# Four graph layers on one core: DVE operands kept in PSUM, feed-forward normalisation moved to ACT

**Profiler page.** How to read it: one execution, slowest core, us unless ns; L and a number is a source line. 1 busy time by engine, 2 the same in 40 slices (tenths; PEclk the granted TensorE clock), 3 DMA queues, 4 the chain that set the end, 5 groups by cost and what they waited for, 6 DMA issues and landing times. The chain is left out here.

```text
span 7045.1 us, 93572 instructions
## 1 busy us (share of the span) xinstructions
PE 4514.6 (64%) x17989; PEld 2656.6 (38%) x17989; DVE 4722.2 (67%) x13978; ACT 2606.9 (37%) x5243; POOL 4499.4 (64%) x4820
## 2 busy tenths in 40 slices
PE   4566653444488788755888878888866656655530
PEld 1133322333355455433444433333334444443320
DVE  6788876677544456697777769999963334445568
ACT  2244442343333333476333333333322323322237
POOL 1166666777677777633777744444457777777766
PEclk7588886777799899899999989999987778889985
DMA  3333334444477788798223222222246678889989
GB/s 116 129 99 92 98 86 143 138 133 135 120 200 196 210 255 268 249 368 318 79 80 81 81 64 76 75 75 76 75 125 199 196 225 266 269 259 311 317 292 339
DMA packets 900525, 1217.67 MB, mean 173 GB/s; under 512 B 125383, under 2 KB 532122, under 8 KB 900294
## 3 DMA queue, kind: packets, MB, share of 16 engines
q1 hardware_dynamic: 774130, 968.42, 43.9%
q0 software_dynamic: 122304, 245.49, 11.5%
q10 hardware_dynamic: 3910, 1.98, 0.1%
HBM read 789.45 MB, written 426.51 MB: 173 GB/s over the span
## 5 line engine op out<-in xcount | busy, mean ns | idle before, releaser
L1036 POOL DMA_INDIRECT pair<-sage_y,at_pair x588 | 620.1, 1055 | 200.4 <-issue 171.0
L597 POOL DMA_INDIRECT sorted<-sort_cargo,sort_place x392 | 388.9, 992 | 216.4 <-issue 114.6
L1036 POOL DMA_INDIRECT pair<-conv_y,at_pair x392 | 424.5, 1083 | 134.1 <-issue 103.4
L1028 POOL DMA_INDIRECT sage_rows<-pair,at_other x392 | 396.3, 1011 | 131.7 <-issue 117.7
L1128 PE MATMUL sage_p_m<-sage_ut,all_w 128*128 128x512 f32 x588 | 377.4, 729 | 153.4 <-DVE sage_ot L1243 150.1
L1965 ACT ACTIVATE ffn_hidden<-ffn_p_h,vec 128x512 f32<-128x512 f32 x392 | 269.4, 687 | 508.6 <-PE ffn_p_h L1931 508.6
L1931 PE MATMUL ffn_p_h<-ffn_xt,Wf 128*128 128x512 f32 x784 | 419.4, 640 | 0.9 <-ACT ffn_xt L1958 0.9
L1940 PE MATMUL ffn_p_f<-ffn_hidden,Wf 128*128 128x512 f32 x784 | 418.5, 626 | 0.0
L1834 POOL TENSOR_TENSOR ffn_shifted<-ffn_mv,eps 128x4 f32<-128x4 f32 x294 | 59.1, 201 | 552.4 <-DVE ffn_mv L1865 552.4
L1159 ACT ACTIVATE sage_ut<-sage_p_t 128x512 f32<-128x512 f32 x294 | 175.8, 598 | 610.8 <-PE sage_p_t L1114 596.9
L530 PE MATMUL sort_look<-sort_base,sort_oh_turned 128*128 128x391 f32 x784 | 355.8, 583 | 9.6 <-DVE sort_junk L483 9.6
(11 more groups left out here) (318 smaller groups left out, 14558.2 us busy)
## 6 DMA issues: line engine op xcount, KB each, us to landing
sage_a<-pair SPq DMA_DIRECT2D x196, 512.0 KB
pair<-sage_yo SPq DMA_DIRECT2D x294, 256.0 KB
pair<-layer_zeros SPq DMA_DIRECT2D x98, 512.0 KB
pair<-conv_yo SPq DMA_DIRECT2D x196, 256.0 KB
conv_a<-pair SPq DMA_DIRECT2D x98, 512.0 KB
value_a<-pair SPq DMA_DIRECT2D x98, 512.0 KB
last_a<-pair SPq DMA_DIRECT2D x98, 512.0 KB
sage_same<-same SPq DMA_DIRECT2D x147, 256.0 KB
```

The lines of the kernel that those rows point to most:

```text
L597: pool.indirect_dma_start(out=k.sorted_dram[w][:, :], out_offset=bass.IndirectOffsetOnAxis(ap=place[w][:, s, j:j + 1], axis=0), in_=cargo[ ...
L1028: pool.indirect_dma_start(out=rows[:, b % 4, j * W:(j + 1) * W], out_offset=None, in_=source[0:NPAD, :], in_offset=bass.IndirectOffsetOnAx ...
L1036: pool.indirect_dma_start(out=halves, out_offset=bass.IndirectOffsetOnAxis(ap=k.at_pair[:, t:t + 1], axis=0), in_=y[:, b % 4, j * D:(j + 1 ...
```

**Old kernel.**

| | before |
|---|---|
| median of 3 runs | 7053.62 us |
| time of the profiled execution | 7046.85 us |
| its span in the profile | 7045.1 us |
| PE busy | 4514.6 us (64%) |
| DVE busy | 4722.2 us (67%) |
| ACT busy | 2606.9 us (37%) |
| POOL busy | 4499.4 us (64%) |
| the 3136 indirect DMAs of attentions and layers, busy on POOL | 3237.7 us, mean 1.032 us |
| sum of their idle time before them, "issue" (about 0.30 us each) | about 940 us |

**Computes.**

```python
x = _layernorm(x + _L0_gnn_ref(x, edge_index, node_vec, W, att))      # attention over edges, grouped by source
x = _layernorm(x + _L1_gnn_ref(x, edge_index, edge_weight1, ...))     # two gated layers
x = _layernorm(x + _L2_gnn_ref(x, edge_index, Wq, Wk, Wv, Wo, ...))   # attention with maximum, then feed-forward
x = _layernorm(x + _L3_gnn_ref(x, ..., src, dst))                     # three layers with the mean of neighbours
# L0: alpha = exp(leaky(al[row] + ar[col])) * pos[col]
#     out = segment_sum(alpha / rowsum[row] * h[col], row)
# L1, twice: relu(x @ fc1 + segment_sum(w * x[src], dst) @ conv + (x @ fc2) * (x @ fc3))
# L2: scores = q[row].k[col] / 4; exp(scores - smax[col]); out = segment_sum(v[row] * alpha, col)
#     x1 = layernorm(x + out @ Wo); layernorm(x1 + gelu(x1 @ Wf1 + bf1) @ Wf2 + bf2)
# L3, thrice: h @ Ws.T + (segment_sum(h[src], dst) / deg) @ Wn.T + b
```

**Change tried.** In `layer0`, `layer2` and the five layers several intermediate results are written back into the PSUM bank that they were computed from, so that the next DVE operation reads one operand from PSUM and one from SBUF where it read two from SBUF. In `layer2` two copies by ACT go, the two turned inputs share one bank and are turned and copied one after the other. In `sage0` the copy of the messages by ACT goes. In `ffn` DVE no longer normalises the input and the output: ACT does, from an offset and a scale, in pieces of 128 columns between the pieces of the Gelu, and the lags of the stages are larger.

```diff
+        p_alpha, p_msg = p_nv, p_h
+        osum = ps("osum", [P, 2, 512])
+        h_ready = sem("h_ready")
...
+            def keep_h(b, s, turn):
+                act.wait_ge(h_done, b + 1)
+                if later(b, 1):
+                    act.wait_ge(msg_done, b)
+                act.copy(h[:, :], p_h[:, :]).then_inc(h_ready, 1)
...
                 dve.wait_ge(nv_done, b + 1)
-                if later(b, 1):
-                    dve.wait_ge(asum_done, b)
-                    dve.wait_ge(msg_done, b)
-                dve.tensor_tensor(alpha[:, :], ex[:, :], p_nv[:, :], ALU.mult).then_inc(alpha_done, 1)
+                dve.tensor_tensor(p_alpha[:, :], ex[:, :], p_nv[:, :], ALU.mult).then_inc(alpha_done, 1)
                 dve.wait_ge(alpha_done, b + 1)
-                dve.wait_ge(h_done, b + 1)
-                if later(b, 1):
-                    dve.wait_ge(osum_done, b)
-                dve.tensor_tensor(msg[:, :], alpha[:, :], p_h[:, :], ALU.mult).then_inc(msg_done, 1)
+                dve.wait_ge(h_ready, b + 1)
+                dve.tensor_tensor(p_msg[:, :], p_alpha[:, :], h[:, :], ALU.mult).then_inc(msg_done, 1)
                 dve.wait_ge(lines_in[s], turn * 16 + 16)
                 if later(b):
                     dve.wait_ge(inv_done, b - 1)
-                dve.tensor_tensor_scan(asum[:, s % 2, :], same[:, s, :], alpha[:, :], 0.0 if not later(b, 1) else asum[:, 1 - s % 2, BLK - 1:BLK],
+                dve.tensor_tensor_scan(asum[:, s % 2, :], same[:, s, :], p_alpha[:, :], 0.0 if not later(b, 1) else asum[:, 1 - s % 2, BLK - 1:BLK],
                                        ALU.mult, ALU.add).then_inc(asum_done, 1)
                 dve.wait_ge(msg_done, b + 1)
                 if later(b):
                     dve.wait_ge(out_done, b - 1)
-                dve.tensor_tensor_scan(osum[:, s % 2, :], same[:, s, :], msg[:, :], 0.0 if not later(b, 1) else osum[:, 1 - s % 2, BLK - 1:BLK],
+                dve.tensor_tensor_scan(osum[:, s % 2, :], same[:, s, :], p_msg[:, :], 0.0 if not later(b, 1) else osum[:, 1 - s % 2, BLK - 1:BLK],
                                        ALU.mult, ALU.add).then_inc(osum_done, 1)
...
-        msg, total = sb("msg", [P, 2, BLK]), sb("total", [P, 2, BLK])
...
+        total = ps("p_total", [P, 2, 512]) if mean else sb("total", [P, 2, BLK])
...
             def keep_msg(b, s, turn):
                 act.wait_ge(e_turned, b + 1)
-                if later(b):
-                    act.wait_ge(total_done, b - 1)
-                act.activation(msg[:, s % 2, :], p_x[:, s % 2, :], ACT.Relu if relu else ACT.Identity).then_inc(msg_done, 1)
+                act.activation(p_x[:, s % 2, :], p_x[:, s % 2, :], ACT.Relu).then_inc(msg_done, 1)
...
             def weigh(b, s, turn):
                 dve.wait_ge(e_turned, b + 1)
                 dve.wait_ge(lines_in[s], turn * 32 + 32)
-                if later(b):
-                    dve.wait_ge(total_done, b - 1)
                 if relu:
-                    dve.scalar_tensor_tensor(msg[:, s % 2, :], p_x[:, s % 2, :], 0.0, scale[:, s, :], ALU.max, ALU.mult).then_inc(msg_done, 1)
+                    dve.scalar_tensor_tensor(p_x[:, s % 2, :], p_x[:, s % 2, :], 0.0, scale[:, s, :], ALU.max, ALU.mult).then_inc(msg_done, 1)
                 else:
-                    dve.tensor_tensor(msg[:, s % 2, :], p_x[:, s % 2, :], scale[:, s, :], ALU.mult).then_inc(msg_done, 1)
+                    dve.tensor_tensor(p_x[:, s % 2, :], p_x[:, s % 2, :], scale[:, s, :], ALU.mult).then_inc(msg_done, 1)
 
             def add_up(b, s, turn):
                 first = isinstance(b, int) and b == 0
-                dve.wait_ge(msg_done, b + 1)
+                dve.wait_ge(e_turned if mean and not relu else msg_done, b + 1)
                 dve.wait_ge(lines_in[s], turn * 32 + 32)
                 if later(b, 1):
                     dve.wait_ge(total_done, b)
                 if later(b):
                     dve.wait_ge(avg_done if mean else e_multiplied, b - 1)
-                dve.tensor_tensor_scan(total[:, s % 2, :], same[:, s, :], msg[:, s % 2, :], 0.0 if first else total[:, 1 - s % 2, BLK - 1:BLK],
+                dve.tensor_tensor_scan(total[:, s % 2, :], same[:, s, :], p_x[:, s % 2, 0:BLK], 0.0 if first else total[:, 1 - s % 2, BLK - 1:BLK],
                                        ALU.mult, ALU.add).then_inc(total_done, 1)
...
-        p_s, p_d, p_kd, p_qs, p_qd, p_v, p_inv, p_y = (ps(n, [P, 512]) for n in ("p_s", "p_d", "p_kd", "p_qs", "p_qd", "p_v", "p_inv", "p_y"))
-        p_score, p_self, p_sel = p_qs, p_qd, p_v
+        p_x, p_k, p_qs, p_qd, p_vs, p_vd, p_b, p_y = (ps(n, [P, 512]) for n in ("p_x", "p_k", "p_qs", "p_qd", "p_vs", "p_vd", "p_b", "p_y"))
+        p_score, p_self, p_best, p_before, p_sel, p_inv, p_weights = p_qs, p_qd, p_b, p_b, p_k, p_k, p_vd
...
-            def turn_rows(b, s, turn):
+            def turn_sources(b, s, turn):
                 pe.wait_ge(rows_in[s], turn * (32 * TB) + 32 * TB)
                 if later(b, 1):
                     pe.wait_ge(x_ready, b)
-                for rows, out_ in ((xs_rows, p_s), (xd_rows, p_d)):
-                    for j in range(TB):
-                        ins = pe.transpose(out_[:, j * P:(j + 1) * P], rows[:, s, j * D:(j + 1) * D], k.ident[:, :])
+                for j in range(TB):
+                    ins = pe.transpose(p_x[:, j * P:(j + 1) * P], xs_rows[:, s, j * D:(j + 1) * D], k.ident[:, :])
+                ins.then_inc(s_turned, 1)
+
+            def turn_targets(b, s, turn):
+                pe.wait_ge(xs_ready, b + 1)
+                for j in range(TB):
+                    ins = pe.transpose(p_x[:, j * P:(j + 1) * P], xd_rows[:, s, j * D:(j + 1) * D], k.ident[:, :])
                 ins.then_inc(rows_turned, 1)
...
             def values(b, s, turn):
                 if later(b, 1):
-                    pe.wait_ge(inv_done, b)
-                    pe.wait_ge(vd_ready, b)
-                pe.matmul(p_v[:, :], k.W["Wv"], xs[:, s % 2, :], start=True, stop=True).then_inc(vs_done, 1)
-                pe.wait_ge(vs_ready, b + 1)
-                pe.matmul(p_v[:, :], k.W["Wv"], xd[:, s % 2, :], start=True, stop=True).then_inc(vd_done, 1)
+                    pe.wait_ge(osum_done, b)
+                pe.matmul(p_vs[:, :], k.W["Wv"], xs[:, s % 2, :], start=True, stop=True).then_inc(vs_done, 1)
+                if later(b, 1):
+                    pe.wait_ge(ssum_done, b)
+                pe.matmul(p_vd[:, :], k.W["Wv"], xd[:, s % 2, :], start=True, stop=True).then_inc(vd_done, 1)
...
-            steps(pe, [(1, queries), (2, pick), (1, score), (0, turn_rows), (2, spread_out), (1, values), (2, project)], EDGE_BLOCKS)
+            steps(pe, [(1, queries), (2, pick), (1, score), (0, turn_sources), (2, spread_out), (0, turn_targets), (1, values), (2, project)], EDGE_BLOCKS)
...
-            def keep_v(b, s, turn):
-                act.wait_ge(vs_done, b + 1)
-                if later(b):
-                    act.wait_ge(pv_done, b - 1)
-                act.copy(vs[:, s % 2, :], p_v[:, :]).then_inc(vs_ready, 1)
-                act.wait_ge(vd_done, b + 1)
-                if later(b):
-                    act.wait_ge(gv_done, b - 1)
-                act.copy(vd[:, s % 2, :], p_v[:, :]).then_inc(vd_ready, 1)
...
                 dve.wait_ge(ex0_done, b + 1)
-                dve.wait_ge(vs_ready, b + 1)
+                dve.wait_ge(vs_done, b + 1)
+                dve.tensor_tensor(p_vs[:, :], ex0[:, :], p_vs[:, :], ALU.mult).then_inc(pv_done, 1)
+                dve.wait_ge(neg_done, b + 1)
+                dve.wait_ge(vd_done, b + 1)
                 if later(b, 1):
                     dve.wait_ge(vsum_done, b)
-                dve.tensor_tensor(pv[:, :], ex0[:, :], vs[:, s % 2, :], ALU.mult).then_inc(pv_done, 1)
-                dve.wait_ge(neg_done, b + 1)
-                if later(b, 1):
-                    dve.wait_ge(ssum_done, b)
-                dve.tensor_tensor(weights[:, :], ex0[:, :], neg_self[:, :], ALU.subtract).then_inc(weights_done, 1)
-                dve.wait_ge(vd_ready, b + 1)
-                dve.tensor_tensor(gv[:, :], neg_self[:, :], vd[:, s % 2, :], ALU.mult).then_inc(gv_done, 1)
+                dve.tensor_tensor(gv[:, :], neg_self[:, :], p_vd[:, :], ALU.mult).then_inc(gv_done, 1)
+                dve.wait_ge(gv_done, b + 1)
+                dve.tensor_tensor(p_weights[:, :], ex0[:, :], neg_self[:, :], ALU.subtract).then_inc(weights_done, 1)
                 dve.wait_ge(weights_done, b + 1)
                 dve.wait_ge(keep_done, b + 1)
                 if later(b):
                     dve.wait_ge(picked, b - 1)
-                dve.tensor_tensor_scan(ssum[:, s % 2, :], keep[:, :], weights[:, :], 0.0 if not later(b, 1) else ssum[:, 1 - s % 2, BLK - 1:BLK],
+                dve.tensor_tensor_scan(ssum[:, s % 2, :], keep[:, :], p_weights[:, :], 0.0 if not later(b, 1) else ssum[:, 1 - s % 2, BLK - 1:BLK],
```

(116 more changed lines are left out.)

62 lines of the change are left out of this document (26 added, 36 removed).

**After the run.** Faster: a run takes 3.5% less time than it did.

The changed kernel takes 6805.76 us (median of 4 runs, 6802.17 to 6819.34) against 7053.1 us of the kernel before (here the median of 4 runs): a ratio of 0.9649, 95% interval [0.9628, 0.967], about 247 us less. The profiled execution has a span of 6803.8 us, 241.3 us under that of before.

A forecast was written before the change was run, and what follows sets the result against it. POOL's indirect DMAs were taken to bound the attentions and layers, DVE the feed-forward stage. From 7054 us, 115 us came off for the former and 50 us for the latter: about 6890 us, range 6780 to 6995 us.

The forecast's parts named there:

- POOL sets the pace of the attentions and layers and DVE that of the feed-forward stage: POOL issues 3136 indirect DMAs one behind the other; in `ffn` DVE is busy for 366 of 400 us.
- an indirect DMA waits for DVE's operations with two SBUF operands: Attentions and layers: the change frees on POOL the time DMAs wait for DVE; about 224 us of 3237.7 is stretch.
- the stretched DMA of `sage0`: A DMA begun within a scan reading two SBUF operands lasted 1.68 us, ending 0.08 us after the following average.
- 60% of the 224 us of stretch: Attentions and layers: share of POOL's DMA stretch over 0.961 us each taken as saved, 130 us.
- 15 of 130 us: Of 130 us saved on POOL about 115 reach the end, as `conv2` and `sage2` come near the DMA engines' limit.
- a period of 10.4 to 9.9 us, 50 us in all: `ffn`: DVE gives normalisation to ACT and stops being full; the node block period falls, saving 50 us.
- The cost that was allowed for: `ffn`: Gelus interleaved with two pieces of ACT each stretch PE's two matmul chains; period expected about 9.9 us.
- The way to the other side: `layer2` and `ffn` loops lengthen by 3 us in 49 blocks and 1 in 98, stretch stays: about 7290 us; slower 0.05.

**Why the prediction was right, and where its sizes were off.**

The main cause of the 247 us. In the attentions and layers POOL issues 3136 indirect DMAs in a row, and one that is near its beginning while VectorE (DVE) runs an operation with two SBUF operands is held until that operation ends: 159 of 159 that began 0.15 to 0.9 us into such a scan of 1.28 us in the five layers took 1.10 to 1.94 us, where 0.94 to 1.00 is usual. With an operand in PSUM the hold is gone: of 141 that began there after the change none took over 1.00 us. The DMAs' time on POOL fell from 3237.7 to 3067.0 us and these stages became 152.8 us shorter; with these parts of the change alone the kernel took 6897.25 us, 156 us less than before. The cause is shown by putting operations back in `conv1` and `sage0`: two DVE products per edge block with both operands in SBUF made these two stages 18.5 us longer, the same two with one operand in PSUM left each within 1.2 us of what it was, and one scan of 1.22 us with both in SBUF made them 44.5 us longer, as much as the change had taken off (43.5 us). In the other five stages the operands weren't tried one by one; there the cause rests on the durations: all 487 DMAs of over 1.1 us before, and all 133 after, overlap a DVE operation with two SBUF operands. The second cause is that DVE set the pace of the feed-forward stage and lost work: the stage went from 1044.2 to 954.6 us, and lasted 1048.0 us when that work alone was given back to DVE.

That POOL sets the pace of the attentions and layers and DVE that of the feed-forward stage: right on both.

That an indirect DMA waits for DVE's operations with two SBUF operands: right. The Trainium skill, page "SBUF — State Buffer", section "SBUF: two separate sides", says that the shared way into SBUF is locked for a whole instruction when a DVE operation has two SBUF inputs and a GpSimd one reads SBUF, and that the later one blocks. The trace agrees: a DMA that began 0.40 us into a scan in `conv1` took 1.63 us, and the mean of these gathers after the change is 0.958 us.

That the stretched DMA of `sage0` lasted to the end of the average behind the scan, 0.08 us after it: a coincidence of times, misread as a cause. In `conv1`, where no average follows, held DMAs end 0.75 to 0.81 us after the scan; 0.80 us after its scan is where the one in `sage0` ended too. The scan alone accounts for it. `sage0`, which lost scan and average, gained 21.0 us, no more than the 22.5 us of `conv1`, which lost only the scan.

That 60% of the 224 us of stretch goes, 130 us: the step that was mis-sized. No sum stood behind the 60%, and no price for a long operation against a short one. Even by its share of time the change takes away 70% of what DVE did with two SBUF operands in these stages (928 of 1333 us, the sum of the records), and the short operations that stay, the sums of pairs and three in `layer2`, cost POOL less than in proportion. A DMA waits for what is left of one operation, so a long operation both catches more DMAs and holds each longer: one scan of 1.22 us cost 44.5 us where two products with 1.38 us in all cost 18.5 us. The change takes the long ones away, and 76% of the stretch went, 170.7 us.

That part of it is lost on the way to the end, 15 of 130 us, because `conv2` and `sage2` come near the limit of the DMA engines: the size was fair, the place was not. The loss is 18 of 170.7 us and shows as more idle time of POOL ahead of the DMAs (1108.1 to 1126.4 us). `conv2` and `sage2` have only 5.5 us of it, while `layer2` and `layer0` have 8.5 us, and there the DMA engines were busy for 28 to 47% of the time. Beyond the 0.30 us ahead of every DMA nearly all of the rise is idle time that ended with ACT's copies of the results (80.7 to 98.3 us in all). So most of the loss is waiting for ACT; that the DMA engines have a part in it wasn't tested.

That feed-forward falls from a period of 10.4 to 9.9 us, 50 us in all: mis-sized. It fell from 10.38 to 9.47 us, and the stage by 89.6 us. With the input and output normalised by DVE again and the larger lags kept, the stage lasted 1048.0 us, so the gain is the work that DVE lost, and the lags gave nothing in sum. The cost that was allowed for, that ACT's pieces between the Gelus stretch PE's two matmul chains, didn't come: their matmuls took 598 and 619 ns in the mean, 640 and 626 before, and ACT still waited 215 us for the first of the two. PE's granted clock in a stretch of 400 us rose from 0.97 to 1.00; how much of the gain is owed to that wasn't separated. A cost that I had not seen stood against it: the product with g2 rose from 0.69 to 1.50 us, because in the new order it coincides with POOL's sum (it was at 1.50 us also with DVE normalising again). Before the change, that sum coincided with the output's normalisation, whose 458 ns a piece fell to 338 once it no longer did: part of the time priced as DVE's work was probably a wait for POOL too. With the product with g2 reading from PSUM the kernel took 6745.78 us, 60 us less again.

The way to the other side, a longer loop in `layer2` and in feed-forward, did not come: `layer2` became 33.9 us shorter.

**What to carry to other kernels.**

Where POOL issues indirect DMAs without pause, look at the spread of their durations, not at the mean alone, and lay what DVE runs beside the long ones: a DVE operation with two SBUF operands costs POOL time, and one long operation more than several short ones of the same sum. An operand left in PSUM costs DVE next to nothing here (the real scan takes 1.28 us either way) and frees POOL. The same holds the other way round: after an order is changed, look for a DVE operation that has doubled in length without a change of its own, as it may now stand behind one of POOL's.

**What the runs showed of the hardware.**

- A held indirect DMA ended 0.75 to 0.81 us after a DVE scan with two SBUF operands (159 DMAs in the five layers before, such as 2001.98 to 2002.73), and 0.81 to 0.86 us after a product of 0.69 us (29 DMAs that began 0.15 to 0.4 us into one, with two such products put in), not directly at its end: after the hold, most of its usual 0.95 us was still to be done. The scan itself was not slowed by the DMA (1.28 us).
- The hold is mutual. DVE's product with g2 took 1.53 us where it began 0.29 us into POOL's sum of 1.27 us: it ended 0.55 us after that sum. With one operand in PSUM it took 0.69 us, begun 0.30 us into the sum. By the rule in the Trainium skill, page "SBUF — State Buffer", section "SBUF: two separate sides", the product waits for the whole of POOL's instruction; the rows fit, since 0.55 us is within its usual 0.69 us.
- DVE's reads and writes of PSUM were about as fast as those of SBUF in these kernels: of the products put in, those with two SBUF operands took 0.685 us and those with an operand in PSUM 0.680 us; with the result in PSUM too, in `layer2`, 0.69 to 0.70 us.
